# Ten row buffers and six up-weight buffers for the sorted blocks of an expert layer

### What is the reference?

```python
scores = sigmoid(xf @ gate_w + bias)                       # 8 experts
top_scores, top_idx = top_k(scores, 2)
top_scores = top_scores / (sum(top_scores) + 1e-06)
w = zeros((T, E)).at[arange(T)[:, None], top_idx].add(top_scores)
up = einsum('th,ehi->tei', xf, up_w) + up_b                # 128 -> 512
hact = gelu(up)
eo = einsum('tei,eih->teh', hact, down_w) + down_b         # 512 -> 128
combined = einsum('teh,te->th', eo * 0.1, w)
shared = (gelu(xf @ sw_up + sb_up) @ sw_down + sb_down) * 0.1
out = shared + combined
out = out / (max(abs(out), axis=-1) + 1e-06)
x = x + 0.5 * out
```

### What was edited?

The rows of sorted blocks get ten buffers in place of four, and the up weights six in place of four. The six added row buffers and the two added weight buffers are no new memory: they lie in `hidden[1]`, one of the two buffers into which the GELUs of the listed experts write. Two waits are added for that. The queue of loads waits, ahead of block 4, for the down products of everything before the blocks; and ScalarE waits, before it writes `hidden[1]` for the next listed expert, for the scaled result of the last block.

```diff
-X_BUFS, Y_BUFS, T_BUFS, U_BUFS = 4, 6, 3, 4
+OWN = 4
+X_BUFS, Y_BUFS, T_BUFS, U_BUFS = 10, 6, 3, 6
@@ tiles
-        xb = sb("xb", [P, X_BUFS, ROW])
-        passed = xb[0:1, :, :].rearrange("p i r -> p (i r)")[:, 0:HB * E1].rearrange("p (j e) -> p j e", j=HB)
+        own_x = sb("xb", [P, OWN, ROW])
+        passed = own_x[0:1, :, :].rearrange("p i r -> p (i r)")[:, 0:HB * E1].rearrange("p (j e) -> p j e", j=HB)
+        xb = [own_x[:, i, :] for i in range(OWN)]
+        xb += [hidden[1][:, k, i * ROW:(i + 1) * ROW] for k in (0, 3) for i in range(L // ROW)]
-        up_now = [sb(f"up_now{i}", [P, I1]) for i in range(U_BUFS)]
+        up_now = [sb(f"up_now{i}", [P, I1])[:, :] for i in range(OWN)] + [hidden[1][:, k, :] for k in (1, 2)]
@@ the queue of loads (SyncE)
             for j in range(HB):
+                if j == OWN:
+                    sp.wait_ge(s.down_done, ND * 2 * trips + NB)
                 load_block(j)
                 load_up(j)
@@ a listed expert (ScalarE)
                 for t in range(ND):
+                    if last == 0 and t == 1:
+                        act.wait_ge(s.y_ready, HB)
                     gelus(n, buf, t)
```

More of the change, by code:

```diff
@@ L1408, in moe_ffn @@
         y_id = [sb(f"y_id{i}", [P, 1], mybir.dt.int32) for i in range(Y_BUFS)]
-        yb = [[up_now[2 * i + k][:, :].rearrange("p (c d) -> p c d", c=NC) for k in range(2)] for i in range(2)]
+        yb = [[up_now[2 * i + k].rearrange("p (c d) -> p c d", c=NC) for k in range(2)] for i in range(2)]
         pU = [ps(f"pU{i}", [P, L]) for i in range(NI)]
@@ L1441, in load_block @@
                     sp.wait_ge(s.y_ready, j - X_BUFS + 1)
-                sp.dma_start(xb[:, j % X_BUFS, :], sorted_rows[j * P:(j + 1) * P, :]).then_inc(xb_in[j % X_BUFS], 16)
+                sp.dma_start(xb[j % X_BUFS], sorted_rows[j * P:(j + 1) * P, :]).then_inc(xb_in[j % X_BUFS], 16)
             def load_up(j):
@@ L1447, in load_up @@
                     sp.wait_ge(s.bup_done, j - U_BUFS + 1)
-                sp.dma_start(up_now[j % U_BUFS][:, :], ins["L1_ffn_up_w"][e]).then_inc(up_in[j % U_BUFS], 16)
+                sp.dma_start(up_now[j % U_BUFS], ins["L1_ffn_up_w"][e]).then_inc(up_in[j % U_BUFS], 16)
             def load_results(b):
@@ L1774, in blocks @@
                     dve.wait_ge(xb_in[j % X_BUFS], 16 * (j // X_BUFS + 1))
-                    dve.tensor_copy(y_id[j % Y_BUFS][:, :], xb[:, j % X_BUFS, ID:ID + 1])
+                    dve.tensor_copy(y_id[j % Y_BUFS][:, :], xb[j % X_BUFS][:, ID:ID + 1])
                     dve.wait_ge(s.bdown_done, j + 1)
@@ L1780, in blocks @@
                     dve.wait_ge(s.y_taken, j + 1)
-                    dve.tensor_scalar(y[j % Y_BUFS][:, :], yt[j % 2][:, :], xb[:, j % X_BUFS, WEIGHT:ROW], None, ALU.mult
+                    dve.tensor_scalar(y[j % Y_BUFS][:, :], yt[j % 2][:, :], xb[j % X_BUFS][:, WEIGHT:ROW], None, ALU.mult
                                       ).then_inc(s.y_ready, 1)
@@ L1843, in turn @@
                     pe.wait_ge(s.xT_taken, j - 1)
-                pe.transpose(pU[2 + j % 2][:, 0:P], xb[:, j % X_BUFS, 0:D], g.identf[:, :]).then_inc(s.turned, 1)
+                pe.transpose(pU[2 + j % 2][:, 0:P], xb[j % X_BUFS][:, 0:D], g.identf[:, :]).then_inc(s.turned, 1)
             def block_up(j):
```

### What did one profiled run look like?

The page is one execution under the profiler, slowest core; times in us unless marked ns, Lnnn a source line. Parts: engine busy times, 40 slices in busy tenths (PEclk is TensorE's granted clock), DMA queues, the critical chain, the costliest instruction groups (busy, mean ns, idle before and its releaser), DMA issues. The chain is left out here.

```text
span 1536.6 us, 27757 instructions
## 1 busy us (share of the span) xinstructions
PE 1331.8 (87%) x8392; PEld 718.9 (47%) x8392; DVE 963.3 (63%) x2050; ACT 820.1 (53%) x1727; POOL 543.9 (35%) x741
## 2 busy tenths in 40 slices
PE   2896899999999789699977896898998879987797
PEld 1671222222222268477777663221222257777665
DVE  5687788988889367441222275799999942232237
ACT  0220788888888624344345453665765444444542
POOL 3122233231231032353033303788887715113310
PEclk9995899999999989799999997799989889999999
DMA  5820222122221020112145311444444321145522
GB/s 108 123 84 1 69 79 73 33 75 80 73 73 33 2 34 2 49 35 60 51 126 145 116 44 56 141 161 145 145 139 146 99 64 51 29 106 140 142 79 69
DMA packets 133378, 125.86 MB, mean 82 GB/s; under 512 B 30764, under 2 KB 98298, under 8 KB 133257
## 3 DMA queue, kind: packets, MB, share of 16 engines
q1 hardware_dynamic: 126592, 115.63, 27.3%
q0 software_dynamic: 4544, 8.47, 1.6%
q10 hardware_dynamic: 2120, 0.28, 0.2%
HBM read 90.35 MB, written 31.34 MB: 79 GB/s over the span
## 5 line engine op out<-in xcount | busy, mean ns | idle before, releaser
L1193 DVE TENSOR_REDUCE at_nm<-at_mx 128x2 f32<-128x1024 f32 x256 | 304.0, 1220 | 40.8 <-PE at_mx L1036 39.4
L1139 ACT ACTIVATE at_probs<-at_ring 128x512 f32<-128x512 f32 x512 | 269.4, 605 | 47.5 <-PE at_ring L1048 45.8
L1553 ACT ACTIVATE m_hidden<-m_pU,m_up_b 128x512 f32<-128x512 f32 x192 | 131.1, 687 | 118.5 <-PE m_pU L1796 116.8
L1803 PEld LDWEIGHTS m_pD<-m_down,m_hidden 128*128 128x128 f32 x1536 | 177.4, 192 | 17.7 <-issue 17.7
L2345 POOL TENSOR_TENSOR ss_hc<-ss_h,ss_c_all 128x512 f32<-128x512 f32 x128 | 161.6, 1269 | 53.9 <-DVE ss_h L2515 47.6
L1803 PE MATMUL m_pD<-m_down,m_hidden 128*128 128x128 f32 x1536 | 177.6, 275 | 0.0
L1796 PE MATMUL m_pU<-m_xT_all,m_up 128*128 128x512 f32 x384 | 175.4, 603 | 2.5 <-DVE m_yt L1777 1.4
L1048 PE MATMUL at_ring<-at_qq,at_kk 51*128 51x512 bf16 x512 | 163.4, 386 | 7.0 <-ACT at_probs L1139 6.1
L1036 PE MATMUL at_mx<-at_kk,at_qq 48*128 48x512 bf16 x512 | 155.8, 397 | 13.7 <-DVE at_nm L1193 9.1
L2515 DVE TENSOR_TENSOR_SCAN ss_h<-ss_pA,ss_beta 128x512 f32<-128x512 f32 x128 | 155.2, 1215 | 15.1 <-issue 6.5
L1524 POOL DMA_INDIRECT pair_rows<-m_y,m_y_id x78 | 75.7, 970 | 238.7 <-DVE m_y L1781 227.5
(11 more groups left out here) (341 smaller groups left out, 2036.7 us busy)
## 6 DMA issues: line engine op xcount, KB each, us to landing
ss_dtb<-ss_dt_rows SPq DMA_DIRECT2D x128, 256.0 KB
m_up_now<-in_L_ffn_up_w_dram SPq DMA_DIRECT2D x78, 256.0 KB
at_qq<-q_stack SPq DMA_DIRECT2D x64, 96.0 KB, 2.3
at_kk<-k_stack SPq DMA_DIRECT2D x64, 96.0 KB, 2.3
sorted_rows<-empty_row SPq DMA_DIRECT2D x2, 2535.0 KB, 24.4
m_xb<-sorted_rows SPq DMA_DIRECT2D x78, 65.0 KB
m_down_all<-in_L_ffn_down_w_dram SPq DMA_DIRECT2D x16, 256.0 KB, 4.5
m_up_now<-pair_rows SPq DMA_DIRECT2D x16, 256.0 KB, 3.2
```

Of the source, the lines that this page charges most:

```text
L1139: act.activation(probs[:, (slot % 2) * GH + ORDER[j], :], ring[bank][:, :], ACT.Exp, scale=SCALE).then_inc(s.exp_done, 1)
L1193: dve.tensor_reduce(nm[group % 2][:, 2 * (pair % 2) + parity, 2 * half:2 * half + 2], mx[parity][:, :, :], AX.X, ALU.max, negate=True).the ...
L1553: act.activation(hidden[t % 2][:, k, :], pU[k][:, :], ACT.Gelu, bias=up_b[buf][:, k:k + 1]).then_inc(s.gelu_done, 1)
L1803: last = pe.matmul(pD[t % 2][:, c, :], hidden[t % 2][:, k, c * P:(c + 1) * P], down[buf][:, k, :], start=(k == 0), stop=(k == NI - 1))
```

### What were the times without the change?

| what | value |
|---|---|
| time, median of three runs | 1534.47 us |
| the profiled execution's own time | 1538.37 us |
| its span | 1536.6 us |
| mean granted TensorE clock | 0.943 |
| TensorE busy | 1331.8 us (87%) |
| VectorE busy | 963.3 us (63%) |
| ScalarE busy | 820.1 us (53%) |
| GpSimd busy | 543.9 us (35%) |
| rows of sorted blocks loaded | 78 loads of 65.0 KB |
| up weights of sorted blocks loaded | 78 loads of 256.0 KB |

### Did it help?

Run time went down by 3.9%.

The changed kernel takes 1470.09 us, the median of four runs (1466.68 to 1477.36), against 1533.38 us before (four runs, 1529.25 to 1539.84): a ratio of 0.9606 with a 95% interval of 0.9569 to 0.9642. That is about 60 us less, between 55 and 66 (the quotient of the two medians, 0.9587, lies inside the interval); the range that was predicted began at 1489 us.

What follows compares the result with a forecast made beforehand. The prediction took TensorE to have the most work in the sorted stretches but to be held by late row loads. Removing 39.5 us of idle time, less 2 us for surfacing waits, gave 1497 us, range 1489 to 1513 us.

Steps and rivals of the forecast that it cites:

- the wait of the transpose for its rows: Sorted blocks: TensorE idle before transposes until row loads land, 18.5 and 21.0 us; ten row buffers should remove it.
- the weights come second: Load queue in the sorted blocks: the load of the up weights stands behind the load of rows.
- TensorE's own pace: Sorted blocks without the wait: 2.0 to 2.1 us each, 39 blocks in 78 to 82 us, against 103 and 106.
- the transfers would keep up: Loads in the stretches: from 131 and 130 GB/s at 0.50 to some 165 GB/s at a share near 0.63.
- The rival, transfers that get no quicker: Deeper-queued loads win nothing; held loads and GELUs add some 3 us a stretch: 1540 us; within 1% had 0.09.
- the two new waits cost little: Loads from the fifth block on go out about when before; GELUs behind the stretch wait for blocks TensorE awaits anyway.
- the sum: Both stretches together: 39.5 us of idle time gone, 2 us taken back, giving 1497 us.
- 18.5 + 21.0 = 39.5 us: TensorE's idle time before transposes that row loads ended, first plus second stretch, all claimed to go.
- The 2 us that it took back: Allowance in the stretches for other waits surfacing behind the removed ones: 2 us.
- the lengths, 103 and 106 us: The two stretches of sorted blocks before the change, set against 78 to 82 us at TensorE's pace.

### Why was the prediction right in its direction and wrong in its size?

The main cause of the measured outcome is that a row buffer was given back too late. Before, the load of a block's rows could go out only when the block four before it was scaled, and the rows reached TensorE 0.9 us late in the mean of the cycles: 2.83 us a block in place of 1.90. (A landing took 2.3 us in the median where it could be read, in a kernel with the same four row buffers.) With the buffers in place the two stretches of 39 blocks went from 109.2 and 109.3 us to 76.3 and 76.4 us. Ten row buffers with four weight buffers do it alone (1468.58 us); six weight buffers with four row buffers bring nothing that shows (1530.65 us, ratio 1.0006, 0.997 to 1.0042); and four and four buffers, with the rows' given back after the transpose and two small copies, do the same as ten (1469.12 us).

- That the wait of the transpose for its rows would go and TensorE would run at its own pace was right. The idle time of TensorE in the stretches fell from 23.66 and 24.71 us to 1.43 and 1.41 us. So was it right that the weights come second: their load stands behind the rows in the queue.
- That TensorE's own pace is 2.0 to 2.1 us a block, 78 to 82 us a stretch, was near: it is 1.90 us, and 76.3 us. The figure came from two groups of up products 1.99 us apart. TensorE was not idle between them, but the block followed a stop, and its first down product was followed after 0.21 us in place of 0.11.
- That the transfers would keep up was right. They rose from 126 to 181 GB/s and from 0.48 to 0.64 of their engines' time, where 165 GB/s at 0.63 was estimated for a smaller gain. The rival, transfers that get no quicker, did not come. A load of 65 KB landed later at this rate, in 3.3 us against 2.3, which ten buffers hide. With five row buffers, at 168 GB/s and 2.8 us, single late landings still stop TensorE and the kernel took 1484.39 us.
- That the two new waits cost little was right. No wait of TensorE answers to them, and the kernel without them is no faster.
- The step that failed is the sum. Its main term was "18.5 + 21.0 = 39.5 us" gone, the idle time of TensorE that the profile puts down to the loads of rows; the measured term is 32.9 us in each stretch, 65.8 us. The 2 us that it took back, for waits that would surface, did not come. The idle time that ended is already more than the waits named: 23.66 - 1.43 and 24.71 - 1.41, or 45.5 us, since part of the idle time was put down to other releasers. The other 20.3 us came out of time counted as busy: the same 663 matmuls took 85.54 and 84.59 us before and 74.87 and 74.99 us after. The clock is not the reason, since the second stretch has a granted clock of 1.00 in both kernels, the upper of its two levels, 2.4 GHz; in the first it was 0.98 before, which may hold some of that stretch's 10.7 us.
- Where the busy time went can be followed in the records of the second stretch. A matmul of these groups has a record of 275 ns, and in a dense stream the next starts 0.11 us later. TensorE fell idle 33 times in this stretch before and 3 times after. Each time the last record runs out alone, 0.275 - 0.111 = 0.164 us that count as busy and overlap no other matmul: 30 x 0.164 = 4.9 us of the 9.6. The other 4.7 us are starts that lie further apart under a record that still runs, most of them in the block behind a stop: the record of its transpose is 0.33 us in place of 0.27, and that of its first down product 0.30 to 0.37 in place of 0.28, with the next start 0.14 to 0.21 us later. In the lines below, from the first stretch before (L1844 is the transpose, L1861 the down products), a block behind a stop comes first and one without a stop second. Why the first matmuls behind a stop are slower stays open; no run took it apart.

```profile
813.81 0.33 PE L1844 MATMUL m_pU<-identf,m_xb 128*128 128x128 f32 x1 [2.04 <-DMA m_xb<-sorted_rows]
814.88 1.15 PE L1861 MATMUL m_pD<-m_down_all,m_hidden 128*128 x8
815.86 0.27 PE L1844 MATMUL m_pU<-identf,m_xb 128*128 128x128 f32 x1
816.87 1.06 PE L1861 MATMUL m_pD<-m_down_all,m_hidden 128*128 x8
```

- The prediction had the better method in hand and did not reconcile it with its sum. It set the lengths, 103 and 106 us, against 39 blocks at TensorE's own pace, 78 to 82 us, and that gives some 103 + 106 - 2 x 80 = 49 us. The lengths were windows that fell short; from first transpose to last down product they are 109.2 and 109.3 us, which gives 58 us (218.5 - 160). At the pace that the changed kernel shows it is 65.8 us.

The Trainium skill says, in Perfetto Trace Analysis, under Identifying the Most-Contended Engine, that the matmuls' busy share is no good measure of how close TensorE is to its roofline, because pipelined instructions look smaller in the trace. This trace agrees that it is no good measure: the same matmuls at the same granted clock show 84.59 us of busy time when they wait often and 74.99 us when they do not.

The Trainium skill gives, in DMA: Bandwidth & Descriptors, under Anatomy of one DMA, a fixed cost of about 2.0 us for a transfer on GpSimd's path. The loads here are issued by SyncE, so it is no direct check; their median of 2.3 us for 65 KB in the kernel with four row buffers, at 127 GB/s, lies a little above it, and 3.3 us in the changed kernel, at 181 GB/s, well above.

What stays open: of the 71.8 us between the two profiled spans 6.0 us lie outside the stretches. The medians differ by 63.3 us and the ratio's interval allows 55 to 66 us, so they may be scatter between executions. The traces of the other kernels tell a part. The first stretch starts at 763.8 us before and at 760.8 us after; with four row and six weight buffers it starts at 761.5 us, so most of these 3.0 us come and go without the gain. From the end of the first stretch to the start of the second the two kernels whose rows arrive late take 489.2 and 488.7 us, the one with five row buffers 487.2 us, and the three whose rows are in time 486.0 to 486.3 us; with one trace of each kernel it is not shown what links them.

### What carries over to other kernels?

Size a ring of buffers by its cycle: write down what the release of a buffer waits for, how many blocks the consumer runs ahead of it, and the delay of release, issue and landing; the ring costs time when (work per block + delay) / (buffers less the blocks run ahead) is over the work per block, here (1.90 + 3.76) / 2 = 2.83 against 1.90 us. The delay of 3.76 us was fitted to the 2.83 us, so this case tests the rule only by the other kernels: with five buffers it gives 1.89 to 2.05 us, and the mean was 2.08, but as most blocks at 1.90 us and a few held up by late landings. Leave room for such landings. Before adding buffers, look at which late reader holds the buffer: one weight per row held the rows here until the very end of the block, and a copy of it, beside that of the row's number, freed them. And value a removed wait by the length of the stretch less the blocks at their unhindered pace, not by the idle time that the profile names: here the named wait was 39.5 us and the gain in the stretches 65.8.

### What did the runs show of the hardware?

TensorE's busy time is not a constant of the work: 75.0 us dense and 84.6 us with 33 stops, for the same 663 matmuls at a granted clock of 1.00. The first matmuls behind a stop are slower: a transpose is followed after 0.165 us in place of 0.11, and the first down product after 0.14 to 0.21 us. The landing of a 65 KB load was longer where the transfers were busier, with medians of 2.3, 2.8 and 3.3 us at 127, 168 and 181 GB/s in the stretch; no run varied the rate alone. With five buffers single landings ranged from 1.9 to 4.1 us.
